# Four graph layers on eight cores: the Laplacian applied ahead of the weights, the fourth norm rebuilt from row sums, fewer loads, new instruction orders

### What is the reference?

```python
h = relu(layernorm(x));  x = x + relu(heads(h, adj))      # 8 heads of 32: tanh(A * (Xc Xp^T)) Xp
h = relu(layernorm(x));  x = x + gcn(h, adj)
h = relu(layernorm(x));  x = x + elu(attention(h, adj))   # one head, leaky relu, masked softmax
h = relu(layernorm(x));  x = x + conv3(conv2(conv1(h)))   # relu after conv1 and conv2
return x

def gcn(X, A, W, b):                       # the second layer
    A_hat = A + eye
    d = A_hat.sum(-1) ** -0.5
    L = A_hat * d[:, :, None] * d[:, None, :]
    return L @ (X @ W + b)

def conv(X, A, W, b):                      # three times in the fourth layer
    return A @ (X @ W) + b
```

### What was edited?

Second layer: the relu and the scale are applied to the centred rows by VectorE (`scaled_relu`), and the Laplacian product then takes these rows as its stationary operand, which gives the transposed form that the weight product needs; the 16 separate transposes of this layer are gone. The bias enters the residual through the row sums of the Laplacian: 8 small matmuls (`rsum`), a multiplication by VectorE, and two steps a graph on GpSimd (`rb`, `bias1`). Fourth layer: `residual2` also gives the row sums; VectorE centres (`normalise2c`), ScalarE squares and sums, GpSimd raises to -0.5, and VectorE scales and clips (`normalise3`). An added column in `xn` carries the epsilon, so that GpSimd needs one operation for a scale instead of two (or four). Loads: each adjacency comes with its transpose in one transfer, biases and small vectors come with the weights, and the host lays pairs of graphs out contiguously. TensorE runs 13 instead of 11 warm-up matmuls on zeros and 6 more (`FILLERS`) behind the first projection. START has other numbers for nearly all steps.

```diff
-    WARM_UPS = 11
+    WARM_UPS = 13
+    FILLERS = 6
...
+        adj_in = sbs("adj_in", [P, 2, PAIR, N])
+        adjT, adj_sb = ([t[:, i] for t in adj_in] for i in range(2))
...
-        squared = sbs("squared", [P, PAIR, D])
-        xn = sbs("xn", [P, PAIR, D])
+        squared = sbs("squared", [P, PAIR, D + 1])
+        xn_all = sb("xn", [P, STREAMS, PAIR, D + 1])
...
             def load_adj(s):
-                sp.dma_start(adj_in[s][:], pair(adj, s)).then_inc(s_adj[s], 16)
-            def load_adjT(s):
-                sp.dma_start(adjT[s][:], pair(adj_t, s)).then_inc(s_adjT[s], 16)
+                sp.dma_start(adj_in[s][:], adj[s]).then_inc(s_adj[s], 16)
...
+            nc.gpsimd.memset(xn_all[:, :, :, D:D + 1], D * math.sqrt(D * EPS))
...
                 def step(q):   # inverse_std, GpSimd
-                    nc.gpsimd.tensor_scalar(inv_std, squares[s][:, g:g + 1], float(D), EPS * D * D, ALU.mult,
-                                            ALU.add).then_inc(s_veps[l], 1)
-                    nc.gpsimd.tensor_tensor(inv_std, inv_std, minus_half[:, 0:1], ALU.pow).then_inc(s_rstd[l], 1)
+                    nc.gpsimd.tensor_tensor(rstd[s][:, g:g + 1], squares[s][:, g:g + 1], minus_half[:, 0:1],
+                                            ALU.pow).then_inc(s_rstd[l], 1)
-            def scale3(q):     # four GpSimd operations: add eps, negate mean, pow, multiply
...
+            def laplacian_bias(q):
+                nc.gpsimd.tensor_scalar(lap_bias[s][:, g, :], bg_sb, lap_sums[s][:, g:g + 1], None,
+                                        ALU.mult).then_inc(s_lap_bias, 1)
+            def residual0_bias(q):
+                nc.gpsimd.tensor_tensor(x_res[s][:, g, :], x_res[s][:, g, :], lap_bias[s][:, g, :],
+                                        ALU.add).then_inc(s_biased, 1)
...
-            def normalise3(q): # ScalarE
-                nc.scalar.activation(xn[s][:, g, :], x_res[s][:, g, :], ACT.Relu, bias=shift[s][:, g:g + 1],
-                                     scale=rstd[s][:, g:g + 1]).then_inc(s_norm[3], 1)
+            def laplacian_out(q):
+                nc.scalar.activation(chunks_of(hT_r[q // PAIR][0], q), bank_chunks(q),
+                                     ACT.Identity).then_inc(s_lap_hi, 1)
...
-            def stats3(q):     # VectorE
-                nc.vector.bn_stats(stats[s][:, g, :], x_res[s][:, g, :]).then_inc(s_stats[3], 1)
...
-            def gcn_out(q):
-                nc.vector.scalar_tensor_tensor(out=u[s][:, part(g, D)], in0=bank_of(q)[:, 0:D], scalar=rstd[s][:, g:g + 1],
-                                               in1=bg_sb[:], op0=ALU.mult, op1=ALU.add).then_inc(s_gcn, 1)
+            def scaled_relu(q):
+                nc.vector.tensor_scalar(xn[s][:, g, 0:D], xn[s][:, g, 0:D], rstd[s][:, g:g + 1], 0.0, ALU.mult,
+                                        ALU.max).then_inc(s_scaled, 1)
+            def laplacian_sums_out(s):
+                nc.vector.tensor_tensor(lap_sums[s][:], bank[s][:, D:D + 2 * PAIR:2], dinv[s][:], ALU.mult).then_inc(s_sums, 1)
...
+            def normalise3(q):
+                nc.vector.tensor_scalar(xn[s][:, g, 0:D], xn[s][:, g, 0:D], rstd[s][:, g:g + 1], 0.0, ALU.mult,
+                                        ALU.max).then_inc(s_last_norm, 1)
...
             def project_first(g):   # TensorE
+                if g == PAIR - 1:
+                    for _ in range(FILLERS):
+                        mm(score_ps[:, 0, 0:P], zeros[:], zeros[:])
...
+            def laplacian_sums(s):
+                for g in range(PAIR):
+                    last = mm(bank[s][:, D + 2 * g:D + 2 * (g + 1)], lapT[s][:, part(g, N)], ones[:])
+                last.then_inc(s_sums_ps, 1)
             def laplacian(q):
-                mm(bank_of(q)[:, 0:D], lapT[s][:, part(g, N)], u[s][:, part(g, D)]).then_inc(s_lap_ps, 1)
+                for f in range(KC):
+                    last = mm(bank_of(q)[:, part(f, N)], xn[s][:, g, part(f, P)], lapT[s][:, part(g, N)])
+                last.then_inc(s_lap_ps, 1)
```

More of the change, by code:

```diff
@@ L23 @@
[L23 to L47, removed]
@@ L73 @@
[L73 to L80, removed]
@@ L99 @@
[L99 to L103, removed]
+    heads_hi=(0,),
+    relu0g=(1, 2),
+    project_out=(3, 9, 15, 21),
+    relu0=(None, 4, 6, 14),
+    transform_out=(5, 13, 19, 26),
+    nodes_out=(7, 24, 29, 35),
+    tanh0=(8, 22, 27, 36),
@@ new lines @@
+    gcn_hi=(10,),
+    tanh1=(11, 20, 30, 33),
+    conv1_w_hi=(12,),
+    attend_out=(16, 28, 34, 44),
+    conv3_w_hi=(17,),
+    conv2_w_hi=(18,),
+    square1=(25, 23, 39, 37, 42, 43, 52, 54),
+    lh_out=(31, 38, 56, 51, 46, 48, 68, 62),
+    att_hi=(32,),
+    square2=(40, 49, 71, 61, 57, 60, 93, 85),
+    relu2=(41, 50, 73, 67, 59, 64, 90, 82),
+    wh_out=(45, 55, 79, 78, 66, 72, 98, 89),
+    z_out=(47, 58, 83, 81, 69, 75, 103, 97),
+    exp=(53, 65, 88, 86, 74, 80, 105, 100),
+    elu_exp=(63, 70, 96, 95, 84, 87, 109, 110),
@@ new lines @@
+    square3=(76, 77, 102, 107, 91, 99, 118, 114),
+    ah_out=(92, 94, 108, 111, 101, 106, 124, 121),
+    conv1_out=(104, 116, 112, 128),
+    support2_out=(115, 113, 122, 123, 120, 117, 132, 131),
+    conv2_out=(119, 127, 125, 135),
+    support3_out=(126, 136, 133, 134, 129, 130, 137, 138),
+    stats0=(0, 2, 8, 7, 12, 11, 18, 17),
+    variance0=(1, 3, 10, 9, 13, 14, 22, 21),
+    heads_lo=(4,),
+    normalise0=(5, 6, 15, 16, 19, 20, 32, 30),
+    degrees=(23, 29, 28, 31),
+    relu0_lo=(None, 24, 25, 35),
@@ new lines @@
+    mask_scores0=(26, 37, 43, 54),
+    mask_scores1=(27, 36, 45, 50),
+    adj_mask=(48, 38, 49, 33),
+    att_cols=(34,),
+    residual0=(40, 39, 53, 51, 61, 58, 74, 73),
+    normalise1=(42, 41, 55, 57, 63, 65, 76, 78),
+    rsum_out=(44, 60, 68, 94),
+    norm1b=(47, 46, 69, 64, 70, 72, 93, 86),
+    lh_lo=(52, 62, 91, 82, 75, 77, 109, 98),
+    residual1=(56, 67, 99, 87, 81, 84, 115, 111),
+    normalise2=(59, 71, 101, 89, 85, 88, 122, 113),
+    relu2_lo=(66, 80, 107, 100, 90, 96, 128, 119),
@@ new lines @@
+    logits=(79, 92, 121, 118, 102, 112, 142, 135),
+    reciprocal=(83, 97, 125, 124, 110, 116, 145, 138),
+    elu_relu=(95, 104, 134, 139, 120, 127, 153, 152),
+    residual2=(103, 106, 136, 141, 123, 129, 156, 154),
+    normalise2c=(105, 108, 137, 144, 126, 133, 160, 157),
+    normalise3=(114, 117, 143, 150, 131, 140, 164, 161),
+    ah_lo=(130, 132, 149, 155, 146, 147, 168, 167),
+    conv1_hi=(148, 162, 158, None),
+    conv1_lo=(151, 163, 159, None),
+    conv2_hi=(165, 171, 169, None),
@@ new lines @@
+    conv2_lo=(166, 173, 170, None),
+    residual3=(172, 178, 177, 175, 174, 176, 179, 180),
+    scale0=(0, 1),
+    scale0p=(None, 2, 3, 6),
+    lap_b=(7, 5, 4, 8),
+    gcn_lo=(9,),
+    lap_a=(10, 11, 12, 15),
+    lap_c=(13, 25, 18, 27),
+    conv2_w_lo=(14,),
+    conv1_w_lo=(16,),
+    scale1=(19, 17, 29, 28, 31, 32, 43, 40),
+    conv3_w_lo=(20,),
+    rb=(23, 21, 42, 35, 34, 33, 49, 48),
+    bias1=(24, 22, 44, 39, 36, 37, 51, 52),
+    att_lo=(26,),
+    scale2=(30, 38, 53, 46, 45, 50, 63, 58),
@@ new lines @@
+    normalise_probs=(41, 47, 61, 60, 55, 57, 67, 65),
+    scale3=(54, 56, 66, 68, 62, 64, 71, 69),
+    bias_less_one=(59,),
+    residual2_bias=(72, 70, 75, 78, 73, 76, 74, 77),
+    transpose0g=(0, 1),
+    project0g=(2, 3),
+    transpose0=(None, 4, 6, 12),
+    transform=(5, 11, 15, 21),
+    scores=(7, 14, 18, 24),
+    to_nodes=(8, 19, 22, 27),
+    project=(None, 9, 10, 16),
+    attend=(13, 23, 28, 33),
+    back=(17, 26, 30, 39),
+    rsum=(20, 31, 35, 55),
+    lh=(25, 32, 44, 37, 40, 42, 58, 52),
@@ new lines @@
+    gcn=(29, 36, 57, 48, 45, 46, 67, 65),
+    transpose2=(34, 43, 62, 54, 50, 53, 75, 69),
+    wh=(38, 47, 66, 63, 56, 61, 80, 74),
+    spread=(41, 49, 70, 68, 59, 64, 83, 79),
+    product=(51, 60, 78, 77, 71, 73, 87, 86),
+    ah=(72, 76, 85, 89, 81, 84, 99, 95),
+    conv1=(82, 92, 88, 103),
+    support2=(91, 90, 97, 98, 96, 94, 108, 110),
+    conv2=(93, 101, 100, 113),
+    support3=(102, 112, 111, 109, 105, 106, 117, 118),
+    conv3=(104, 119, 116, 114, 107, 115, 120, 121),
+    store=(100, 105, 104, 102, 101, 103, 106, 107),
@@ L120, in pair_of, with build @@
     return max(nth(name, 2 * s), nth(name, 2 * s + 1))
-def build(nc: bass.Bass, x, adj, adj_t, w_heads, Ct, w_gcn, w_att, a_rows, w_convs, columns, b_gcn, b_out, out):
+def build(nc: bass.Bass, x, adj, heads, Ct, gcn, att, convs, out):
     f32 = mybir.dt.float32
@@ L178, in build, with chunked @@
         minus_half = sb("minus_half", [P, PAIR])
-        minus_one = sb("minus_one", [P, PAIR])
         ones = sb("ones", [P, PAIR])
         eps = sb("eps", [P, PAIR])
+        def chunked(t, d):
+            return t[:, 0:KC * d].rearrange("p (k d) -> p k d", d=d)
         Ct_blocks = sb("Ct_blocks", [P, KC, P])
[L183 to L186, removed]
+        heads_in = sb("heads_in", [P, KC * D + 3 * KC])
+        gcn_in = sb("gcn_in", [P, KC * D + D])
+        att_in = sb("att_in", [P, KC * (D + 2) + 2 * D])
```

(120 more changed lines are left out.)

196 lines of the change are left out of this document (65 added, 131 removed).

### What does the profiler show before the change?

How to read it: one execution, slowest core, us unless ns; L and a number is a source line. 1 busy time by engine, 2 the same in 40 slices (tenths; PEclk the granted TensorE clock), 3 DMA queues, 4 the chain that set the end, 5 groups by cost and what they waited for, 6 DMA issues and landing times.

```text
span 92.9 us, 2259 instructions; the slowest of 8 cores (89.9 to 92.9 us)
## 1 busy us (share of the span) xinstructions
PE 86.9 (94%) x778; PEld 77.6 (84%) x778; DVE 68.5 (74%) x208; ACT 65.2 (70%) x177; POOL 50.8 (55%) x122
## 2 busy tenths in 40 slices
PE   5968989999999999989999999998999999999970
PEld 5946979997978889658998988888999899999850
DVE  0068929994999999999997999999999650531260
ACT  5105055479999999977699999979877486845410
POOL 3043602409992189998887778986818978000000
PEclk9999999999999999999999999999999999999998
DMA  0798999910000000000000000000000030000135
GB/s 4 221 263 251 292 240 264 303 33 0 0 7 4 0 11 0 0 4 0 0 7 0 0 0 0 0 4 7 0 0 0 0 113 11 0 0 0 64 105 169
DMA packets 6155, 5.52 MB, mean 59 GB/s; under 512 B 640, under 2 KB 5376, under 8 KB 6144
## 3 DMA queue, kind: packets, MB, share of 16 engines
q1 hardware_dynamic: 6000, 5.12, 19.1%
q10 hardware_dynamic: 144, 0.26, 1.0%
HBM read 4.33 MB, written 1.05 MB: 58 GB/s over the span
## 4 chain that ended last, share of the span: by engine, by line
PE 56%; DVE 22%; issue 5%; POOL 5%; DMA 5%; ACT 4%; DVEq 0%; POOLq 0%; ACTq 0%
PE bank L755 30%; PE score_ps L755 21%; DVE scores_sb L658 5%; DMA x_in<-x 5%; DVE xn L629 3%; DVE x_res L668 2%; DVE a_products L589 2%; DVE u L678 2%; DVE x_res L684 1%; DVE hT_r_lo L643 1%; DVE x_out L737 1%; POOL rstd L365 1%; ACT wh L520 1%; PE score_ps L813 1%; PE bank L813 1%
## 5 line engine op out<-in xcount | busy, mean ns | idle before, releaser
L658 DVE TENSOR_TENSOR scores_sb<-score_ps,adjT 128x1024 f32<-128x1024 f32 x8 | 9.5, 1216 | 1.4 <-PE score_ps L755 1.4
L382 POOL TENSOR_TENSOR rstd<-rstd,minus_half 128x1 f32<-128x1 f32 x16 | 9.0, 563 | 1.3
L509 ACT ACTIVATE scores_sb<-scores_sb 128x1024 f32<-128x1024 f32 x8 | 8.5, 1075 | 0.0
L475 ACT ACTIVATE squared<-xn 128x256 f32<-128x256 f32 x16 | 6.9, 431 | 1.1 <-DVE xn L629 1.0
L629 DVE TENSOR_SCALAR xn<-x_res,sums 128x256 f32<-128x256 f32 x16 | 7.0, 446 | 0.1
L596 DVE BATCH_NORM_STATS2 stats<-x_in 128x6 f32<-128x256 f32 x8 | 3.1, 413 | 5.3 <-DMA x_in<-x 5.3
L493 ACT ACTIVATE uT<-bank,columns_sb 128x256 f32<-128x256 f32 x8 | 3.4, 474 | 5.0 <-PE bank L755 5.0
L434 POOL TENSOR_TENSOR x_res<-x_res,b_sb 128x256 f32<-128x256 f32 x8 | 5.7, 734 | 0.8 <-ACT xn L482 0.8
L482 ACT ACTIVATE xn<-x_res,shift,rstd 128x256 f32<-128x256 f32 x8 | 4.8, 603 | 1.7 <-POOL shift L396 1.7
L755 PE MATMUL score_ps<-zeros 128*128 128x128 f32 x22 | 5.1, 428 | 1.0 <-POOL zeros L341 1.0
L379 POOL TENSOR_SCALAR rstd<-squares 128x1 f32<-128x1 f32 x16 | 3.4, 212 | 4.7 <-ACT squared L475 3.4
(11 more groups left out here) (183 smaller groups left out, 340.5 us busy)
## 6 DMA issues: line engine op xcount, KB each, us to landing
out_x<-x_out SPq DMA_DIRECT2D x8, 128.0 KB, 1.7
x_in<-x SPq DMA_DIRECT2D x3, 256.0 KB, 5.4
W_sb<-w_conv SPq DMA_DIRECT2D x3, 256.0 KB, 6.6
adjT<-adj_t SPq DMA_DIRECT2D x4, 128.0 KB, 6.0
adj_in<-adj SPq DMA_DIRECT2D x4, 128.0 KB, 5.5
Wp_sb<-w_heads ACTq DMA_DIRECT2D x1, 256.0 KB, 4.4
x_in<-x SPq DMA_DIRECT2D x2, 128.0 KB, 4.5
Wg_sb<-w_gcn SPq DMA_DIRECT2D x1, 256.0 KB, 5.2
```

What stands on the lines that cost most here:

```text
L382: nc.gpsimd.tensor_tensor(inv_std, inv_std, minus_half[:, 0:1], ALU.pow).then_inc(s_rstd[l], 1)
L475: nc.scalar.activation(squared[s][:, g, :], xn[s][:, g, :], ACT.Square, scale=1.0 / D, accum_out=squares[s][:, g:g + 1]).then_inc(s_square ...
L509: nc.scalar.activation(t, t, ACT.Tanh).then_inc(s_tanh[i], 1)
L658: nc.vector.tensor_tensor(scores_sb[s % SCORE_BUFFERS][:, part(i, HALF), :].rearrange("p r (c n) -> p (r c) n", n=PN), score_ps[:, part(i, ...
```

### How long did it take before?

| | |
|---|---|
| median of 3 runs | 93.63 us (93.57 to 95.09) |
| the profiled execution's own time | 94.69 us |
| its span on the slowest core | 92.9 us (the cores: 89.9 to 92.9) |
| TensorE busy | 86.9 us, 94% |
| VectorE busy | 68.5 us, 74% |
| ScalarE busy | 65.2 us, 70% |
| GpSimd busy | 50.8 us, 55% |
| mean DMA share in the slices up to 20 us | 0.59 up to 8 us, 0.90 from 8 to 20 us |
| shares of the chain that ended last | PE 56%, DVE 22%, issue 5%, POOL 5%, DMA 5%, ACT 4% |

### What happened to the run time?

Slower: a run takes 2.6% more time than it did.

| | before | after |
|---|---|---|
| median | 94.09 us (4 runs, 93.57 to 95.09) | 96.50 us (4 runs, 96.15 to 98.24) |
| span of the profiled execution | 92.9 us (cores 89.9 to 92.9) | 94.7 us (cores 93.9 to 94.7) |
| TensorE, VectorE, ScalarE, GpSimd busy | 86.9, 68.5, 65.2, 50.8 us | 85.1, 74.5, 64.4, 59.2 us |

The ratio is 1.026, with a 95% interval of 1.016 to 1.037: the kernel became slower, where 91.4 us had been forecast; whether by more than 2% the interval leaves open.

A forecast was written before the change was run, and what follows sets the result against it. The prediction took TensorE, 94% busy, to bound the kernel. From 93.6 us it took 0.9 (TensorE work) and 0.8 (start), added 0.5 (VectorE, longer chains) and took 1.0 (GpSimd, order): 91.4 us, range 89.6 to 93.9.

The forecast's parts named there:

- the term for GpSimd: GpSimd and the step order: fewer scale operations and the new order together were credited with 1.0 us saved.
- 0.9 us for TensorE's work: TensorE: 16 transposes removed, worth 1.8 us, against row-sum matmuls guessed at 0.9 us; net 0.9 us saved.
- 0.8 us for the start: First projection on TensorE: warm-ups may bring full speed earlier, worth up to 1.8 us; with fillers, 0.8 us gained on average.
- the charge of 0.5 us: VectorE's added work and the second layer's longer chain per graph: interleaving four streams hides most, 0.5 us lost.
- The row sums on TensorE: Second layer: 8 matmuls with full weights for two columns, 16 passes, at most 1.8 us, guessed at 0.9 us.
- The 16 transposes that went: Second layer on TensorE: four transposes take 0.44 us on the chain, so removing 16 is worth 1.8 us.
- VectorE's extra work: Layer four: VectorE loses statistics (418 ns) and gains centring and scaled relu (about 446 ns each) a graph, some 3 us.
- a full VectorE: Rival: VectorE, full from 23 to 60 us, delays TensorE and half-speed fillers add 1 us; about 95.5 us; slower had chance 0.14.

### Why was the prediction wrong?

**The main cause: the second layer's bias became 14 us of work on GpSimd, in the stretch where GpSimd had the least to spare.** The product of the bias row with the row sums took 1032 ns a graph and its addition to the residual 732 ns, 16 operations in all, 12 of them between 37 and 57 us. In that stretch GpSimd went from 16.6 to 19.1 us busy of 20. Without these steps (and so without this bias in the output) and with all else of the change in place, the kernel took 93.78 us, 1.002 times the kernel before, against 96.50 us with them; GpSimd was then busy 10.7 us of the 20 and TensorE 19.9 instead of 18.5. GpSimd's share of the chain that ended last fell from 15% to 2%. With the product in a form that takes 642 ns instead of 1032, and nothing left out, it took 95.55 us, and the mean span of cores with a granted clock of 0.99 or more fell from 94.0 to 92.8 us. With the steps in place but nobody reading them it took 97.06 us. So it is GpSimd's time and not the data: scales and probabilities that ScalarE, VectorE and TensorE need come late behind the bias steps, and the chain that ended last stays on GpSimd for 15 us. GpSimd also holds up single VectorE operations (below). How the 2.7 us divide between the two wasn't measured, but the kernel with unread bias steps was as slow although its centrings on VectorE were 22 ns quicker in the mean.

**The step that failed is the term for GpSimd.** The prediction credited 1.0 us for "fewer scale operations on GpSimd and the new order". It counted what GpSimd lost (about 8 us of small operations) and left out what it gained (14 us), although the diff shows both bias steps, and the page before shows the addition of another bias at 734 ns for the same shape (x_res<-x_res,b_sb). GpSimd's busy time rose from 50.8 to 59.2 us. A share of 55% over the whole span looked harmless; the stretches said 11.7 of 15 us from 30 to 45 us and 12.0 of 15 from 45 to 60 us, and the chain that ended last already ran through GpSimd from 59.4 to 62.5 us. A term of +2.7 us stands where -1.0 was written, and with that alone the sum ends at 95.1 us. Without the credits of 0.9 us for TensorE's work and 0.8 us for the start, which came to about nothing, and without the charge of 0.5 us below it ends at 96.3 us. The 2.7 us are measured, so this shows that the terms close and not that they could have been known.

**The row sums on TensorE were mis-sized.** The 16 transposes that went are worth 1.8 us, as forecast. The 16 passes of the row sums were guessed at 0.9 us. After the change a group of four of them starts at 26.80 us and the next matmul at 27.26, another runs from 35.63 to 36.00: 0.37 to 0.47 us for four, 1.7 us in all four groups. Two moving columns cost nearly as much as 128. The net gain on TensorE was about 0.1 us instead of 0.9 us. In the order of time:

```profile
26.80 0.61 PE L770 MATMUL bank<-ones,lapT 128*128 128x2 f32 x4
27.26 1.11 PE L770 MATMUL bank<-uT,Ct_blocks 128*128 128x256 f32 x4
```

**The start: full pace did come earlier, but not as described, and it was worth nothing.** The prediction gave 0.8 us to an earlier full clock, because two more warm-ups would nearly close the idle stretch ahead of the first projection. The projection did go from 3.71 to 1.95 us on the core shown. But that core idled longer than before, 2.09 us instead of 1.17: what differed is that its passes started 0.21 us apart all through the 22 warm-up passes before, and 0.11 us apart in the last ten of the 26 after. Four of eight cores had 1.95 us already. On three of the other four (cores 0, 3 and 4) the pace had reached 0.11 us a pass and fell back to 0.21, with an idle stretch of 1.5 to 2.2 us ahead of the projection; on core 0 the granted clock was 0.67 of full in the mean from 8.4 to 12.3 us, on core 1 it was 1.00. And the 12 passes of fillers (1.34 us) are 0.5 us longer than the wait that they fill. Warm-ups and fillers alone on the kernel before gave 1.001 (0.995 to 1.006) times its time: slow cores gained, quick ones lost about 0.5 us, and the slowest one was no better by an amount that can be measured.

**VectorE's extra work was under-sized, and it stood in no term of the sum.** It was put at some 3 us; the prediction's own figures, 446 ns twice less 418 ns for each of 8 graphs, give 3.8. It is 6.0 us (68.5 to 74.5). About half of the growth is older work that took longer: the casts of the fourth layer, for one, took 688 ns in the mean instead of 418, with the same shape. The prediction named a full VectorE as the strongest way to a slower kernel, at 95.5 us. The time is near that by luck, the engine wasn't: without the bias steps VectorE still has 72.6 us of work on core 0, and the kernel is as fast as before.

GpSimd's part in VectorE's longer durations shows in single operations. Two of these casts in the kernel after, and then what GpSimd did in that stretch:

```profile
72.87 0.41 DVE L738 CAST hT_r_hi<-hT 128x512 fp32r<-128x512 f32 x1
...
75.80 0.95 DVE L738 CAST hT_r_hi<-hT 128x512 fp32r<-128x512 f32 x1
```

```profile
72.08 0.72 POOL L442 TENSOR_TENSOR x_res<-x_res,conv_in 128x256 f32<-128x256 f32 x1
74.47 0.55 POOL L386 TENSOR_TENSOR rstd<-squares,minus_half 128x1 f32<-128x1 f32 x1 [1.68 <-ACT squared L484]
74.99 5.06 POOL L442 TENSOR_TENSOR x_res<-x_res,conv_in 128x256 f32<-128x256 f32 x6
```

The cast takes 0.41 us while GpSimd is idle and 0.95 us beside GpSimd's six additions in a row. A centring shows the same:

```profile
35.49 1.29 DVE L629 TENSOR_SCALAR xn<-x_res,sums 128x256 f32<-128x256 f32 x1
```

```profile
35.34 1.28 POOL L363 TENSOR_TENSOR Wa_r_lo<-att_in,Wa_r_hi 128x516 fp32r<-128x516 f32 x1
36.59 0.66 POOL L406 TENSOR_TENSOR lapT<-lapT,dinv 128x256 f32<-128x256 f32 x1
```

It takes 1.29 us where the quickest take 0.34, and it lies beside wide GpSimd operations with two tensor inputs from end to end. Not every GpSimd operation does this: of the twelve centrings that lie wholly beside scales (rstd, one column) or products of the bias row, eleven took 0.34 to 0.38 us and one took 0.48 us. The Trainium skill (GPSIMD Engine Reference, Specifications) says that GpSimd shares its SBUF interfaces with VectorE, with contention when a VectorE instruction runs in a 2-port perf mode or has two SBUF inputs. The longer durations agree with such contention; in which mode the casts and centrings ran the trace doesn't show.

**The longer chain of a graph in the second layer** (square and power now stand ahead of the product) was charged 0.5 us. The order seems to hide it: with the bias steps gone, the kernel equals the one before. With the order of before nearly kept and the new steps set into it, it took 114.8 us; that suggests that the rebuilt layer leans on its new order, but it doesn't show by how much, because the steps may have been placed badly.

**What stays open.** The fourth layer's new norm was not sized: with the old one put back the kernel took 104.7 us, but ScalarE then waited 8.0 us at a place badly chosen for it. The merged loads weren't tried alone either. Together with the rebuilt second layer and the new order they sum to about zero once the bias steps are gone: cores with a granted clock of 0.99 or more then took 91.2 us in the mean, and 91.4 us in the kernel before with the new warm-ups and fillers alone. The bias in a form that costs GpSimd nothing, which would show what the change is worth with nothing left out, wasn't tried.

### What carries over to other kernels?

Before work goes to an engine because its share of the span is low, read its busy time in the stretch where the work will land, and add up what it gains as well as what it loses. On an in-order engine a step that nobody waits for costs as much as one on the chain if scales or probabilities queue behind it. And read a start-up effect on all cores: a gain that half of them already have does little for the slowest.

### What did the runs show of the hardware?

- GpSimd multiplied a 128x256 float32 tile by a per-partition scalar in 1032 ns, and by the same column as a broadcast tensor operand in 642 ns.
- A VectorE tensor-scalar of 128x256 float32 in SBUF took 0.34 to 1.35 us, a cast of 128x512 to fp32r 0.41 to 0.98 us. The long ones lay beside GpSimd operations with two wide tensor inputs; beside a GpSimd product of a tile with a per-partition scalar, or a power of one column, eleven of twelve tensor-scalars kept to 0.34 to 0.38 us.
- A float32 matmul with 128x128 weights and two moving columns took 0.09 to 0.12 us a pass, against 0.11 us for a transpose of 128 columns.
- TensorE ran the first projection at half pace on four of eight cores of one execution and at full pace on the other four, with the same program. With two more warm-ups ahead of it, 47 of 48 cores in six profiled executions ran it at full pace; the one exception (3.52 us, in the kernel without the bias steps) had idled 1.34 us ahead of it, while another core kept full pace over 2.09 us.
